# Differences of decay sums: from four matmuls per group to GpSimd, with a reordered clamp

**Profile.** One profiled execution on the slowest core, in us unless ns is written; L12 is line 12 of the kernel. 1 busy time (PEld: TensorE's weight loads), 2 busy tenths in 40 slices (PEclk: granted clock), 3 DMA queues, 4 the chain that ended last, 5 costly groups with the idle time before them and its releaser, 6 DMA issues.

```text
span 399.9 us, 7878 instructions
## 1 busy us (share of the span) xinstructions
PE 386.4 (97%) x2693; PEld 278.0 (70%) x2704; DVE 283.6 (71%) x588; ACT 278.9 (70%) x491; POOL 105.6 (26%) x76
## 2 busy tenths in 40 slices
PE   8899899999999999999999999999999999999996
PEld 2568522322322247998989899998989999886686
DVE  0648568888888116897785958667595875977995
ACT  1241368787788743668987889698788978979822
POOL 0600100000000000002745537265553735741000
PEclk9999979999999999999999999999999999999999
DMA  7812496894550000676587676858767596190000
GB/s 264 366 33 49 76 325 193 332 345 137 150 149 2 1 2 0 220 292 263 213 326 284 228 255 234 340 210 282 297 236 263 218 354 246 34 387 0 2 0 26
DMA packets 12156, 76.30 MB, mean 191 GB/s; under 512 B 3832, under 2 KB 5240, under 8 KB 7144
## 3 DMA queue, kind: packets, MB, share of 16 engines
q1 hardware_dynamic: 12136, 76.04, 53.6%
HBM read 71.74 MB, written 0.36 MB: 180 GB/s over the span
## 4 chain that ended last, share of the span: by engine, by line
PE 85%; DVE 5%; DMA 3%; ACT 2%; SPq 2%; issue 2%; POOL 0%; POOLq 0%; ACTq 0%
PE ps L1215 31%; PE ps L1243 11%; PE ps L1035 7%; PE ps L1046 7%; PE ps L1012 6%; PE ps L1350 5%; PE ps L1308 4%; PE ps L967 3%; PE ps L1000 2%; DMA arena_a<-in_ctx 2%; PE ps L1294 2%; SPq L289 2%; PE ps L1257 2%; DMA arena_b<-arena_b 1%; PE ps L1173 1%
## 5 line engine op out<-in xcount | busy, mean ns | idle before, releaser
L688 DVE TENSOR_REDUCE small<-ps 128x1 f32<-128x1024 f32 x64 | 75.6, 1220 | 18.4 <-PE ps L1012 17.7
L431 POOL TENSOR_TENSOR wo_low<-wo,wo_high 128x1024 fp32r<-128x1024 f32 x30 | 70.9, 2389 | 37.1 <-ACT wo_high L549 21.6
L501 ACT ACTIVATE arena_a<-ps 128x512 f32<-128x512 f32 x128 | 67.2, 601 | 18.7 <-PE ps L1035 18.6
L1215 PE MATMUL ps<-xT,wg 128*128 128x128 f32 x576 | 67.1, 275 | 0.0
L1215 PEld LDWEIGHTS ps<-xT,wg 128*128 128x128 f32 x576 | 65.7, 192 | 0.0
L1215 PE MATMUL ps<-xT,wx 128*128 128x128 f32 x512 | 59.2, 276 | 0.0
L1215 PEld LDWEIGHTS ps<-xT,wx 128*128 128x128 f32 x512 | 57.8, 192 | 1.2 <-issue 1.2
L776 DVE SCALAR_TENSOR_TENSOR arena_b<-ps,cpar,arena_b 128x127 f32<-128x127 f32 (+2 forms) x168 | 44.3, 341 | 2.8 <-ACT arena_b L525 2.5
L1035 PE MATMUL ps<-arena_b 98*128 98x512 bf16 x128 | 41.2, 396 | 1.2 <-ACT arena_b L483 0.7
L549 ACT ACTIVATE wo_high<-wo 128x1024 fp32r<-128x1024 f32 x32 | 31.9, 1044 | 14.4 <-DMA wo<-in_wout 14.4
L1012 PE MATMUL ps<-arena_b 96*128 96x512 bf16 x128 | 39.5, 392 | 1.2 <-DVE small L688 0.9
(11 more groups left out here) (161 smaller groups left out, 594.4 us busy)
## 6 DMA issues: line engine op xcount, KB each, us to landing
wx<-in_wx SPq DMA_DIRECT2D x8, 2048.0 KB, 7.7
wg<-in_wg SPq DMA_DIRECT2D x8, 2048.0 KB, 7.7
wo<-in_wout SPq DMA_DIRECT2D x8, 2048.0 KB, 7.7
we<-in_we SPq DMA_DIRECT2D x8, 1024.0 KB, 9.7
arena_a<-in_ctx SPq DMA_DIRECT2D x3, 1024.0 KB, 13.4
arena_b<-arena_b SPq DMA_DIRECT2D x42, 64.0 KB, 2.4
wg<-in_wbc SPq DMA_DIRECT2D x1, 2048.0 KB, 13.0
wo<-in_wbc SPq DMA_DIRECT2D x1, 2048.0 KB, 9.0
```

The source lines that it names most:

```text
L431: pool.tensor_tensor(wo_l[:, 2 * q:2 * q + 2], wo_v[:, 2 * q:2 * q + 2], wo_h[:, 2 * q:2 * q + 2], ALU.subtract).then_inc(wol_ready, 1)
L501: act.activation(pb[:, b % 8], ps[:, score_bank(s, b), :], ACT.Exp, scale=SCALE).then_inc(probs, 1)
L688: dve.tensor_reduce(mx[:, c:c + 1], ps[:, 2 * (c % 2):2 * (c % 2) + 2, :], AX.XY, ALU.max).then_inc(row_maxed, 1)
L1215: last = pe.matmul(ps[:, banks + b // HB, P * (b % HB):P * (b % HB) + P], w[:, b, k], xT[:, k], start=k == 0, stop=k == KC - 1)
```

**Old kernel.**

| what | value |
|---|---|
| median of three runs | 399.71 us (398.87 to 400.18) |
| the profiled execution, its time and its span | 401.67 us, span 399.9 us |
| PE busy | 386.4 us, 97% of the span |
| DVE busy | 283.6 us, 71% |
| ACT busy | 278.9 us, 70% |
| POOL busy | 105.6 us, 26% |
| moved by DMA | 76.30 MB, 191 GB/s on average |
| granted TensorE clock, mean | 0.991 |

**Reference program.**

```python
dt = clip(softplus(dt + dt_bias), DT_MIN, DT_MAX)
dA = swapaxes(dt, token, head) * A            # [head, token]
cs = cumsum(dA, axis=-1)
seg = cs[..., :, None] - cs[..., None, :]     # 128 x 128 differences for each head
Lmat = where(tril, exp(seg), 0.0)
scores = einsum('bclhn,bcshn->bchls', Cc, Bc) * Lmat
Ydiag = einsum('bchls,bcshp->bclhp', scores, xdt)
y = Ydiag + x * D                             # one chunk: no state is carried in
yg = y * silu(gate)                           # then a group norm and the output projection
```

**Patch.** The four difference matmuls and the bf16 parts go away. The cumulated sums stay fp32: one row per head is stored in HBM, and for each group a transfer spreads the group's 16 rows (8 KB) over all 128 partitions, 1 MB in SBUF. TensorE transposes the sums once, so that each head also has them as a column (`cscol`). GpSimd subtracts, in four instructions of 128x512 per group, one group ahead: between the fourth `weights_low` and the skip term. ScalarE's clamps read the differences from SBUF, and the second pair stands in front of the second silu. The wait for the y banks (`u_done`) moves from the difference matmuls to the y matmuls. The constants `csl` and `csr` and their loads are gone, and expert 0 is loaded after the first group's reloads.

```diff
@@ sync
-            sp.dma_start(csl[:], d["csl"]).then_inc(ld_csconst, 16)
-            sp.dma_start(csr[:], d["csr"]).then_inc(ld_csconst, 16)
...
+            def load_cs(g):
+                sp.dma_start(csd_s, d["cs"][bass.ds(g, 1)].to_broadcast([P, GH * P])).then_inc(ld_cs, 16)
+            sp.wait_ge(cs_step, 1)
+            sp.dma_start(d["cs"].rearrange("g (h n) -> (g h) n", h=GH), csrow).then_inc(cs_stored, 16)
             sp.wait_ge(cs_stored, 16)
-            sp.wait_ge(ld_csconst, 32)
-            stack_cs(0)
+            sp.dma_start(dif_s, d["cs"][0:1].to_broadcast([P, GH * P])).then_inc(ld_cs0, 16)
+            load_cs(1)
...
+                if rows and not last:
+                    sp.wait_ge(differences, g * 4 + 8)
+                    load_cs(g + 2)
                 if not last:
-                    sp.wait_ge(seg_psum, g * 4 + 4)
-                    stack_cs(g + 1)
                     sp.wait_ge(gate_psum, g * 2 + 2)
@@ gpsimd
+            def decay_differences(g, first=False):
+                if first:
+                    pool.wait_ge(ld_cs0, 16)
+                else:
+                    pool.wait_ge(ld_cs, g * 16)
+                rows = dif if first else csd_v
+                for c in range(4):
+                    if not first:
+                        pool.wait_ge(clamped, g * 4 + (c - 3))
+                    pool.tensor_tensor(dif[:, c], rows[:, c], cscol[:, bass.ds(g * GH + 4 * c, 4)].unsqueeze(2)
+                                       .to_broadcast([P, 4, P]), ALU.subtract).then_inc(differences, 1)
...
                     weights_low(g - 1, 3)
+                if not last:
+                    decay_differences(g + 1)
                 skip_term(g, first)
...
+            pool.wait_ge(cs_step, 2)
+            decay_differences(0, first=True)
             group(0, first=True)
@@ scalar
                 for c in cs:
-                    act.wait_ge(seg_psum, g * 4 + c + 1)
-                    act.activation(em[:, c], ps[:, 4 + c % 2, :].rearrange("p (h n) -> p h n", h=4),
-                                   ACT.Relu, scale=-1.0).then_inc(clamped, 1)
+                    act.wait_ge(differences, g * 4 + c + 1)
+                    act.activation(em[:, c], dif[:, c], ACT.Relu, scale=-1.0).then_inc(clamped, 1)
...
-                for h in range(2):
-                    silu(g + 2, h, xs)
+                silu(g + 2, 0, xs)
                 if not first:
                     clamps(g, (2, 3))
+                silu(g + 2, 1, xs)
                 decays(g)
@@ vector (cs_parts, four operations, goes)
-            cs_parts()
+            dve.wait_ge(cs_psum, 1)
+            dve.tensor_copy(csrow, ps[:, 7, P:2 * P]).then_inc(cs_step, 1)
             for h in range(2):
                 conv(1, h, par_v[:, 1], banks=2)
+            dve.wait_ge(cst_psum, 1)
+            dve.tensor_copy(cscol[:], ps[:, 4, 0:P]).then_inc(cs_step, 1)
@@ tensor
+            pe.wait_ge(cs_step, 1)
+            pe.transpose(ps[:, 4, 0:P], csrow, ident).then_inc(cst_psum, 1)
...
-                    if n == 2 and between is not None:
-                        segments(between, (2, 3))
...
-            def segments(g, cs):
-                for c in cs:
-                    if c >= 2:
-                        pe.wait_ge(clamped, g * 4 + c - 1)
-                    pe.matmul(ps[:, 4 + c % 2, :], csl[:], csr[:, 512 * c:512 * c + 512],
-                              start=True, stop=True).then_inc(seg_psum, 1)
...
-                    pe.wait_ge(u_done, g * 2)
-                    pe.wait_ge(ld_cs, g * 32 + 32)
-                    segments(g, (0, 1))
-                    out_proj(g - 1, first=second, between=g)
+                    out_proj(g - 1, first=second)
...
                 pe.wait_ge(xdt_ready, g * 2 + 2)
+                if not first:
+                    pe.wait_ge(u_done, g * 2)
```

More of the change, by code:

```diff
@@ L61 @@
 TAPS = 4
-PADW = P + TAPS - 1
 GROUP = GB * P
@@ L65 @@
 DT_MIN, DT_MAX = 0.001, 100.0
-CPARTS = 3
 NE = 8
@@ L104, in build @@
         dA = sb("dA", [P, P])
-        csl = sb("csl", [P, P], BF16)
-        csr = sb("csr", [P, GH * P], BF16)
+        cscol = sb("cscol", [P, P])
         sqs = sb("sqs", [P, P])
@@ L198, in build @@
         otok = wq_s[:, 1024:1024 + DM]
-        (_, xs_s, xdt_s, em_s, _, xd_s, yg_s, yw_s, cb_s) = carve(
-            B, [GB * PADW, 1024, 1024, 2048, 1024, 1024, 1024, 1024, 1024])
+        (xs_s, xdt_s, em_s, xd_s, yg_s, yw_s, cb_s, csd_s, dif_s) = carve(
+            B, [1024, 1024, 2048, 1024, 1024, 1024, 1024, 2048, 2048])
         xs = xs_s.rearrange("p (b n) -> p b n", b=GB)
@@ L212, in build @@
         z, nz, ez, ez1, lnz, dz, rz = (em_s[:, n * P:(n + 1) * P] for n in range(7))
-        csres = em_s[:, 7 * P:8 * P]
-        csparts = em_s[:, 8 * P:8 * P + CPARTS * P // 2].bitcast(BF16).rearrange("p (c n) -> p c n", c=CPARTS)
-        re_ = B[:, GB * PADW:GB * PADW + 4 * DM].rearrange("p (b n) -> p b n", b=4)
+        csrow = em_s[:, 7 * P:8 * P]
+        csd_v, dif = (x.rearrange("p (c h n) -> p c h n", c=4, h=4) for x in (csd_s, dif_s))
+        re_ = B[:, 0:4 * DM].rearrange("p (b n) -> p b n", b=4)
         cmp1 = yg_s[:, 0:64].rearrange("p (e j) -> p e j", e=NE)
@@ L226, in build @@
         be_high, be_ready, wol_last = sem("be_high"), sem("be_ready"), sem("wol_last")
-        cs_stored, ld_cs, ld_csconst = sem("cs_stored"), sem("ld_cs"), sem("ld_csconst")
+        cs_stored, ld_cs0, ld_cs, cst_psum = map(sem, ["cs_stored", "ld_cs0", "ld_cs", "cst_psum"])
         ld_kq = [sem(f"ld_kq{s}") for s in range(SLOTS)]
@@ L244, in build @@
             sem, ["proj_psum", "tap_done", "conv_step", "silu_done", "cpar_set"])
-        cb_psum, cb_ready, cs_psum, cs_step, seg_psum, clamped, decay_done, em_ready = map(
-            sem, ["cb_psum", "cb_ready", "cs_psum", "cs_step", "seg_psum", "clamped", "decay_done", "em_ready"])
+        cb_psum, cb_ready, cs_psum, cs_step, differences, clamped, decay_done, em_ready = map(
+            sem, ["cb_psum", "cb_ready", "cs_psum", "cs_step", "differences", "clamped", "decay_done", "em_ready"])
         xtok_psum, xdt_ready, xd_ready, gate_psum, sg_done, y_psum, u_done, yg_ready = map(
@@ L339, in _, with reload @@
             sp.dma_start(wg[:], d["wg"][0]).then_inc(ld_wg, 16)
[L341 to L350, removed]
+            def load_cs(g):
+                sp.dma_start(csd_s, d["cs"][bass.ds(g, 1)].to_broadcast([P, GH * P])).then_inc(ld_cs, 16)
+            sp.wait_ge(cs_step, 1)
+            sp.dma_start(d["cs"].rearrange("g (h n) -> (g h) n", h=GH), csrow).then_inc(cs_stored, 16)
             sp.wait_ge(cs_stored, 16)
-            sp.wait_ge(ld_csconst, 32)
-            stack_cs(0)
+            sp.dma_start(dif_s, d["cs"][0:1].to_broadcast([P, GH * P])).then_inc(ld_cs0, 16)
+            load_cs(1)
             sp.wait_ge(proj_psum, 4)
             sp.dma_start(wo_v, d["wout"][0]).then_inc(ld_wo, 16)
-            def reload(g, first=False, last=False):
+            def reload(g, first=False, last=False, rows=True):
                 if not last:
@@ L371, in reload @@
                                  ).then_inc(ld_wg, 16)
+            reload(0, first=True)
             load_expert(0, ld_we0)
-            reload(0, first=True)
-            with sp.Fori(1, NG - 1) as g:
+            with sp.Fori(1, NG - 2) as g:
                 reload(g)
+            reload(NG - 2, rows=False)
             reload(NG - 1, last=True)
@@ L436, in group_rstd, with group @@
                 pool.tensor_tensor(grstd, gvar, neghalf, ALU.pow).then_inc(grstd_ready, 1)
-            def group(g, first=False):
+            def group(g, first=False, last=False):
                 if not first:
@@ L455, in _ @@
                 group(g)
-            group(NG - 1)
+            group(NG - 1, last=True)
             weights_low(NG - 1, 1)
@@ L946, in _ @@
         def _(pe):
+            steady = cst[:, 0:256].bitcast(BF16)
             def keep_warm(n, bank):
                 for _ in range(n):
-                    pe.matmul(ps[:, bank, :], identb[:], csr[:, 0:512], start=True, stop=True)
+                    pe.matmul(ps[:, bank, :], identb[:], steady, start=True, stop=True)
             def transpose_xn(n, src, bank, half=None):
@@ L1196, in _ @@
             project_attention(3)
-            pe.wait_ge(ld_csconst, 32)
             keep_warm(13, 4)
@@ L1225, in _, with out_proj @@
             project(wc_v, 2, proj_psum)
-            def out_proj(g, first=False, between=None, last_group=False):
+            pe.wait_ge(cs_step, 1)
+            pe.transpose(ps[:, 4, 0:P], csrow, ident).then_inc(cst_psum, 1)
+            def out_proj(g, first=False, last_group=False):
                 if not first:
@@ L1275, in group @@
                 if first:
-                    pe.wait_ge(ld_cs, 32)
-                    segments(g, (0, 1))
                     pe.wait_ge(silu_done, 4)
@@ L1283, in group @@
                             last.then_inc(cb_psum, 1)
```

(15 more changed lines are left out.)

**After the run.** Faster: a run takes 1.6% less time than it did.

The changed kernel takes 393.2 us (median of 6 runs, 390.83 to 395.22) against 399.38 us of the kernel before beside it: ratio 0.9841, interval 0.9811 to 0.9871. Measured once more on another occasion it took 393.65 us against 398.7, ratio 0.9866 (0.9815 to 0.9916). So it is faster by 5 to 6 us, somewhat less than the 7.9 us of the sum in the prediction, and inside the range.

The account below looks back on a forecast made before the run. The prediction took TensorE to bound the loop: 399.7 us minus 7.7 (seven turns of 1.1) minus 0.2 (first group) gave 391.8 us; it forecast 392.0 us, range 390.2 to 395.0.

Parts of the forecast that it names:

- TensorE bounds the loop and the others follow with slack: In a 23.8 us turn TensorE idles only 0.26 us; the last operand of the y matmuls is ready 2.6 us early.
- 0.92 us of matmuls and 0.26 us of wait make a turn 1.1 us shorter: Per loop turn on TensorE: four bf16 matmuls removed, 0.92 us, plus a 0.26 us wait gone, about 1.1 us saved.
- the second term: TensorE's 0.26 us idle time before the second pair of difference matmuls, counted as saved in each turn.
- seven turns gain it: Seven groups have such a turn, each about 1.1 us shorter: 7.7 us in all.
- the landing of the output weights is set by its own issue: On the queue, the second of two overlapping 2.1 MB loads seemed to land by its own issue, not a bandwidth ceiling.
- the first group gives 0.2 us: In the first group TensorE already waits 0.90 us before the y matmuls; most of 0.92 us lengthens that wait, 0.2 gained.
- the differences cost GpSimd 3.8 us: On GpSimd, a group's 2048 elements of differences take 3.8 us, from 1.92 us for 1024; it sat idle 2.67 us there.
- the decays come about 1 us earlier: Clamps no longer wait for TensorE, second pair runs while ScalarE waits for VectorE: decays about 1 us earlier, keeping slack.
- the skip term ends later and is off the path: GpSimd's skip term ends about 1.2 us later, near 279 us, but is read only after the y matmuls.
- the time would be about 408 us if the 294 GB/s of two overlapping loads were the ceiling of the queue: Rival: at that queue ceiling 7.3 MB a turn takes 25.0 us instead of 23.8; held unlikely, slower overall given 0.05.

**Why the prediction was nearly right, and where it was not.**

The main cause is TensorE's own time. The change takes four bf16 matmuls of 512 columns out of each group, 0.88 us of a turn in the chain of waits, and in the kernel before TensorE's matmuls follow one another through a regular turn of the loop with no gap above 0.05 us. A regular turn fell from 23.81 to 22.92 us. With four such matmuls put back, which wait for nothing and whose result nobody reads, and all else as changed, the turn was 23.82 us again and the time 398.3 us, against 393.65 of the changed kernel and 398.7 of the one before on the same chip. The new wait conditions, the new order of the clamps and the transfers carry none of the gain: they were all there still with the matmuls put back. And with the clamps put back behind the second silu instead, turns without a wait stayed at 22.92 us.

- That TensorE bounds the loop and the others follow with slack: held. Of 2.6 us of slack in front of the y matmuls 1.1 us were left in one regular turn, and 0.4 us in the tightest regular turn, enough.
- That 0.92 us of matmuls and 0.26 us of wait make a turn 1.1 us shorter: the second term was wrong. It was idle time of the weight loads, which run ahead of the matmuls; in the chain of waits the matmuls run through. The turn lost 0.89 us, the matmuls' time alone. Six turns gave 5.3 us instead of 6.6.
- That seven turns gain it: the last one failed. In the first trace it took 25.03 us instead of 24.04, since output weights landed 9.6 us after their issue, ScalarE came late to the silu, and TensorE waited 1.44 us. It is 2.1 us off the prediction, the largest part of what is missing in that trace; the wrong second term is 1.3 us. In further traces of the same kernel or close variants without a matmul put back the last turn took 23.3 to 24.6 us, and single other turns lost 0.7 to 1.4 us after a late landing. With the loads of the x weights left out from the third group on, no turn lost time, and the kernel took 391.39 us, 6.6 us less than the one before on that chip. Seven turns of 0.89 us and the 0.41 us of the first group are 6.6 us too (an estimate from the turns), not the predicted 7.9; that 391.39 us lies near the predicted 392.0 is chance, as the kernel before took 398.03 us there.
- That the landing of the output weights is set by its own issue: true of most in the loop, which took 7.5 to 8.9 us, not of all; single ones took 9.0 to 10.3 us. The load issued in the first group took 12.6 us instead of 7.7, which TensorE didn't feel. The trace of the kernel before has none above 8.3 us, so whether its larger slack would have hidden a late one is not shown.
- That the first group gives 0.2 us, the rest of its 0.92 us becoming a longer wait before the y matmuls: it gave 0.41. The wait there grew from 0.90 to 0.98 us only; a new one of 0.51 us stands before the second half of the transposes, for ScalarE. In the kernel before, the chain of the first group holds the first two difference matmuls (0.43 us with their issue), in front of the C·B products that VectorE waits for, and not the other two.
- That the differences cost GpSimd 3.8 us: 4.03. That the decays come about 1 us earlier: they start 14.8 us into a regular turn instead of 15.65, 0.8 earlier. That the skip term ends later and is off the path: its reader is, but that is not all it does. It now runs while VectorE multiplies the decays, and the first product took 1.79 to 1.87 us in the regular turns instead of 0.69. That eats 1.1 to 1.2 us of slack and TensorE doesn't feel it. With the differences moved behind the skip term, so that they meet the products themselves, the kernel took 402.55 us: the placement ahead of the skip term is worth 8.9 us against 393.65, more than the whole change, and the prediction had no term for it.
- That the time would be about 408 us if the 294 GB/s of two overlapping loads were the ceiling of the queue, which the prediction held unlikely: did not come. The loop moved 319 to 356 GB/s in five of its turns, and leaving out the spreading transfers changed the time by less than 1 us.

In the profiled pair the stretch ahead of the changed block was 1.75 us shorter too. In the seven traces with the new start of the kernel, which drops 0.5 MB of constants, it lay between 165.1 and 168.1 us. Little of this can belong to the change: the kernel with the four matmuls put back has the new start too, and took only 0.4 us less than the one before (0 to 1.7 us by its interval).

**What to carry to other kernels.**

When one engine runs through a loop without a gap, an instruction taken off it is worth its own time in the chain of waits, no more (0.89 us a turn here, of a hoped-for 1.1): an idle entry on the weight-load row is not one on the matmul row. As the bound engine gets faster, the slack of all others shrinks with it (from 2.6 to 1.1 us in one turn here), so look for what can come late, transfers above all. And work moved to GpSimd had a place here where it cost no time and one where it cost more than it brought (393.65 and 402.55 us): put it where VectorE reads PSUM, not where it combines two SBUF tensors.

**What the runs showed of the hardware that I had not expected.**

- A VectorE product of two SBUF tensors waits for a GpSimd instruction that is under way. The first regular turn shows it: the skip term, the first product and the copy of GpSimd that followed.

```profile
203.70 1.92 POOL L419 TENSOR_TENSOR arena_b<-arena_b,par 128x1024 f32<-128x1024 f32 x1
...
204.29 1.87 DVE L885 TENSOR_TENSOR arena_b<-arena_b 128x512 f32<-128x512 f32 x1 [0.92 <-ACT arena_b L584]
...
205.55 0.70 POOL L409 COPY cpar<-par 128x64 f32<-128x64 f32 x1
```

  The product ended 0.54 us after the skip term (203.70 + 1.92 us), as in the other regular turns (0.54 to 0.56 us), and the copy took 0.70 us instead of 0.24. VectorE's convolution steps, which read PSUM and one SBUF tensor, took 0.34 us with and without GpSimd at work, and its reduction of one SBUF tensor 1.21 us either way. The Trainium skill, "SBUF — State Buffer", section "Who interferes with whom", states just this: a VectorE instruction with two SBUF inputs contends with a GpSimd instruction that reads SBUF, one with at most one SBUF input, outside the two-port modes, does not, the shared ports are an exclusive lock, and the order of issue decides who blocks. The traces here agree, in both directions.
- A late landing can come with nearly idle DMA engines. Stretches of 1 us of the kernel after, around the weights issued at 316.40 and taken up at 326.00 us (the last two columns are the share of the 16 DMA engines that is busy, and GB/s; a packet counts where it starts, so a share can pass 1):

```profile
322.00:323.00 1.00, 1.00 (x11) 1.00 (x11) 1.00 (x3) 0.28 (x1) 0.00 (x0) 1.00 0.99 426
323.00:324.00 1.00, 1.00 (x11) 1.00 (x11) 0.34 (x3) 0.00 (x0) 0.55 (x1) 1.00 0.20 82
324.00:325.00 1.00, 1.00 (x16) 0.88 (x16) 0.72 (x1) 0.00 (x0) 0.00 (x0) 1.00 0.04 16
325.00:326.00 1.00, 1.00 (x24) 1.00 (x22) 0.00 (x0) 0.00 (x0) 0.00 (x0) 1.00 1.25 262
```

  After 323.5 us only three packets of 16 KB start, at 323.84, 324.45 and 325.06 us, each 0.61 us long and one behind the other; the packets from 325.56 us on fit the gate weights, issued at 324.59. It looks as if one engine is behind while the others wait; that it is one engine is read from this order and not shown. The late landing of the run without the spreading transfers (9.8 us) shows the same, 33 and 16 GB/s in the two microseconds before its last packet. The latest landing of all does not: behind the weights that the second trace of the changed kernel issued at 199.90 us (10.3 us) the engines moved 360 to 418 GB/s from 204 to 210 us, with the spreading transfer and the gate weights in flight as well. So there may be more than one cause, and why a landing is late stays open.
